# Order of the decay matmuls, and the engine of the bf16 parts, in a gated linear-attention stage

## What was changed

In the attention of the second block:

- TensorE's `arg(i + 1)` moves from the end of an iteration to just behind the scores, ahead of the weighted sum of i - 1; and its four matmuls go mask, rows, mask, rows instead of mask, mask, rows, rows.
- ScalarE's `decay_exp(i + 1)` moves ahead of `numerator(i - 1)`, and the evictions of the late transposes (`turned`, in iterations 2 to 9) move to the end of the iteration.
- the second half's `three_parts`, ten small operations, move from GpSimd (five in iteration 12, five in 13) to VectorE, right behind the scan in iteration 12 and ahead of `maximum`. The first half's parts were on VectorE already.

```diff
--- before.py
+++ after.py
@@ -1380,18 +1380,6 @@
         g = self.EARLY + (i - 2) // 2
         return g if i % 2 == 0 and self.EARLY <= g < 16 else None
 
-    def three_parts(self, w, hf, kind):
-
-        s, e, rest = self.s, w.e, self.gates[:, hf, 0] if kind else self.t1[:, hf]
-        n = 10 * hf + 5 * kind
-        w.wait_ge(s["scan"], 8 * hf + 7)
-        for i in range(3):
-            w.wait_ge(s["parts"], n + 2 * i)
-            e.tensor_copy(self.parts[:, hf, kind, i, :], rest).then_inc(s["parts"], 1)
-            if i < 2:
-                w.wait_ge(s["parts"], n + 2 * i + 1)
-                e.tensor_tensor(rest, rest, self.parts[:, hf, kind, i, :], ALU.subtract).then_inc(s["parts"], 1)
-
     def kt_landed(self, w, p):
         w.wait_ge(self.s_ctx[p % 3], 16 * (p // 3 + 1))
 
@@ -1526,7 +1514,6 @@
                 w.wait_ge(s["qt_sb"], 2 * self.EARLY)
             for b in range(2):
                 e.matmul(psum[:, 2 + b, :], self.ident16[:, :], self.mask16[:, :, :].rearrange("p n t -> p (n t)"), start=True, stop=False)
-            for b in range(2):
                 r = e.matmul(psum[:, 2 + b, :], self.a_row[0:35, p % 2, :], self.m_row[0:35, p % 2, b].rearrange("r n t -> r (n t)"),
                              start=False, stop=True)
             r.then_inc(s["arg"], 1)
@@ -1574,6 +1561,8 @@
             made = self.late_group(i - 2)
             if made is not None:
                 gates(made)
+            if i + 1 < self.NP:
+                arg(i + 1)
             if 0 <= i - 1:
                 weighted(i - 1)
             if made is not None:
@@ -1583,8 +1572,6 @@
                     turn(self.late_group(i - n), n)
             if i == 14:
                 columns(1)
-            if i + 1 < self.NP:
-                arg(i + 1)
             if i == 24:
                 self.fw.pe_rows(w, 7)
             if i == 26:
@@ -1669,14 +1656,10 @@
         for i in range(self.NP + 13):
             if self.late_group(i - 2) is not None:
                 gates(self.late_group(i - 2))
-            if 0 <= i - 1 < self.NP:
-                numerator(i - 1)
-            for n in range(2):
-                if self.late_group(i - n) is not None:
-                    turned(self.late_group(i - n), n)
             if i + 1 < self.NP:
                 decay_exp(i + 1)
             if 0 <= i - 1 < self.NP:
+                numerator(i - 1)
                 square(i - 1)
             if 0 <= i - 11 < self.NP:
                 next_normed(i - 11)
@@ -1692,6 +1675,9 @@
                 self.fw.act_normalise(w, 3, self.minus)
             if i == self.NP + 11:
                 self.fw.act_cast(w, 1)
+            for n in range(2):
+                if self.late_group(i - n) is not None:
+                    turned(self.late_group(i - n), n)
             if i == 11:
                 log_forget(1)
             if i == 14:
@@ -1735,6 +1721,18 @@
             w.wait_ge(s["scan"], 8 * hf + 6)
             e.tensor_scalar(self.t1[:, hf], gf, -1.0, None, ALU.mult).then_inc(s["scan"], 1)
 
+        def three_parts(hf):
+
+            w.wait_ge(s["scan"], 8 * hf + 7)
+            for kind, rest in ((0, self.t1[:, hf]), (1, self.gates[:, hf, 0])):
+                n = 10 * hf + 5 * kind
+                for i in range(3):
+                    w.wait_ge(s["parts"], n + 2 * i)
+                    e.tensor_copy(self.parts[:, hf, kind, i, :], rest).then_inc(s["parts"], 1)
+                    if i < 2:
+                        w.wait_ge(s["parts"], n + 2 * i + 1)
+                        e.tensor_tensor(rest, rest, self.parts[:, hf, kind, i, :], ALU.subtract).then_inc(s["parts"], 1)
+
         def maximum(hf):
             e.tensor_tensor(self.t2[:, hf], self.cs[:, hf], self.gates[:, hf, 1], ALU.add).then_inc(s["scan"], 1)
 
@@ -1799,8 +1797,7 @@
                 log_forget(0)
             if b == 41:
                 scan(0)
-                self.three_parts(w, 0, 0)
-                self.three_parts(w, 0, 1)
+                three_parts(0)
                 maximum(0)
         for i in range(self.NP + 13):
             if i < self.NP:
@@ -1832,6 +1829,7 @@
                 log_forget(1)
             if i == 12:
                 scan(1)
+                three_parts(1)
                 maximum(1)
             if i in (22, 23):
                 self.fw.dve_max(w, i - 22)
@@ -1879,8 +1877,6 @@
                 factor((i - 3) // 2)
             if 0 <= i - 4 < self.LAST:
                 scaled(i - 4)
-            if i in (12, 13):
-                self.three_parts(w, 1, i - 12)
             for q, (first, size) in enumerate(sh.GROUPS[3]):
                 if first + size == 2 * (i - 6) + 2:
                     next_moments(q)
```

## What the kernel has to compute

```python
log_fg = jax.nn.log_sigmoid(fg)
cs = jnp.cumsum(log_fg, axis=2)
log_fg_mat = jnp.where(ltr, cs - jnp.swapaxes(cs, 2, 3), -jnp.inf)
log_D = log_fg_mat + jnp.swapaxes(ig, 2, 3)
max_log_D = jnp.max(log_D, axis=-1, keepdims=True)
D = jnp.exp(log_D - max_log_D)
C = (qk / jnp.sqrt(DH)) * D
normalizer = jnp.maximum(jnp.abs(jnp.sum(C, axis=-1, keepdims=True)), jnp.exp(-max_log_D))
h = jnp.einsum('bhst,bhtd->bhsd', C / (normalizer + EPS), vh)
# h is then normalised per head and scaled; x = x + tanh(g_xattn[1]) * out
```

## The kernel as it stood

| what | value |
|---|---|
| time, median of 3 runs | 1333.7 us (1331.4 to 1335.25) |
| the profiled execution | 1333.7 us, span 1331.9 us |
| busy over the span | TensorE 90%, VectorE 84%, ScalarE 76%, GpSimd 64% |
| 1000 to 1030 us, of 30 | TensorE 29.79, VectorE 26.95, granted clock 1.00 |
| 1030 to 1060 us, of 30 | TensorE 24.21, VectorE 24.37, granted clock 0.83 |
| 1060 to 1090 us, of 30 | TensorE 27.21, VectorE 27.14, granted clock 0.95 |
| 1090 to 1120 us, of 30 | TensorE 24.92, VectorE 29.65, granted clock 0.89 |

### Its profile

One profiled execution on the slowest core, in us unless ns is written; L12 is line 12 of the kernel. 1 busy time (PEld: TensorE's weight loads), 2 busy tenths in 40 slices (PEclk: granted clock), 3 DMA queues, 4 the chain that ended last, 5 costly groups with the idle time before them and its releaser, 6 DMA issues.

```text
span 1331.9 us, 30875 instructions
## 1 busy us (share of the span) xinstructions
PE 1196.4 (90%) x11617; PEld 857.2 (64%) x11672; DVE 1113.9 (84%) x1814; ACT 1016.5 (76%) x1741; POOL 848.5 (64%) x1330
## 2 busy tenths in 40 slices
PE   4699999999999999999977999995799888489898
PEld 3367777777777777777644666664678666244476
DVE  3488988999898889888878899984658799889898
ACT  2387888888888878888747999996455566699897
POOL 2157786867778687777783888875117686888000
PEclk9999999999999999999988999999999799699999
DMA  8676767868776786776300000001655363067199
GB/s 152 119 154 125 140 135 149 146 124 159 126 151 134 145 143 120 132 129 122 103 13 1 1 2 1 1 1 42 187 139 132 85 179 94 0 272 297 43 402 378
DMA packets 124964, 165.71 MB, mean 124 GB/s; under 512 B 47362, under 2 KB 78210, under 8 KB 120450
## 3 DMA queue, kind: packets, MB, share of 16 engines
q1 hardware_dynamic: 124048, 162.95, 51.3%
q10 hardware_dynamic: 768, 0.79, 0.5%
HBM read 76.07 MB, written 35.65 MB: 84 GB/s over the span
## 4 chain that ended last, share of the span: by engine, by line
PE 49%; DVE 14%; POOL 14%; ACT 12%; issue 5%; DMA 3%; SPq 1%; ACTq 0%; DVEq 0%; POOLq 0%
PE psum L591 8%; PE psum L606 7%; PE psum L578 4%; PE psum L566 4%; ACT f_gelu L2164 4%; PE psum L1045 3%; PE psum L636 3%; PE psum L618 3%; POOL rs L911 3%; ACT f_gelu L2156 3%; PE psum L1080 2%; PE psum L543 2%; PE psum L1553 2%; POOL a_fac L1863 2%; PE psum L553 2%
## 5 line engine op out<-in xcount | busy, mean ns | idle before, releaser
L719 ACT ACTIVATE exp_t<-psum 128x512 f32<-128x512 f32 x512 | 278.6, 599 | 105.8 <-PE psum L591 105.8
L791 DVE TENSOR_REDUCE neg_max<-psum 128x8 f32<-128x1024 f32 x256 | 312.6, 1221 | 30.6 <-PE psum L578 22.8
L911 POOL TENSOR_TENSOR rs<-rs,minus_half 128x16 f32<-128x16 f32 x64 | 187.8, 2935 | 5.0
L591 PEld LDWEIGHTS psum<-q_stack,k_stack 50*128 50x128 f32 x2048 | 134.2, 187 | 76.2 <-ACT exp_t L719 41.7
L591 PE MATMUL psum<-q_stack,k_stack 50*128 50x128 f32 x2048 | 170.5, 286 | 1.2 <-ACT exp_t L719 1.2
L606 PE MATMUL psum<-exp_t,v_pad 128*32 128x256 f32 x2048 | 137.9, 387 | 0.4 <-ACT o_nt L729 0.4
L578 PE MATMUL psum<-k_stack,q_stack 48*128 48x256 f32 x1024 | 118.4, 308 | 18.9 <-DVE neg_max L791 15.7
L1045 PE MATMUL psum<-f_w,f_xqt 128*128 128x512 bf16 x482 | 117.9, 386 | 11.3 <-DVE f_hid L1197 3.4
L106 DVE BATCH_NORM_STATS2 norm_stats<-x_state 128x6 f32<-128x256 f32 x256 | 102.0, 412 | 27.3 <-POOL x_state L1284 15.8
L903 POOL TENSOR_TENSOR sq<-u 128x256 f32<-128x256 f32 x64 | 39.3, 614 | 109.0 <-DVE u L812 109.0
L1863 POOL TENSOR_TENSOR a_fac<-a_fac,a_expo 128x16 f32<-128x16 f32 x16 | 52.0, 3247 | 74.5 <-DVE a_fac L1769 74.1
(11 more groups left out here) (239 smaller groups left out, 3039.1 us busy)
## 6 DMA issues: line engine op xcount, KB each, us to landing
k_stack<-k_hi SPq DMA_DIRECT2D x252, 128.0 KB, 4.3
g_scratch<-f_gelu SPq DMA_DIRECT2D x18, 1024.0 KB, 4.6
k_stack<-k_lo SPq DMA_DIRECT2D x126, 128.0 KB, 4.5
f_gelu<-g_scratch SPq DMA_DIRECT2D x12, 1024.0 KB, 11.4
ctx_t<-in_ctx_t SPq DMA_DIRECT2D x32, 256.0 KB, 4.9
x_state<-in_x SPq DMA_DIRECT2D x16, 512.0 KB, 6.3
v_in<-in_ctx SPq DMA_DIRECT2D x32, 256.0 KB, 3.8
v_scratch<-v_in SPq DMA_DIRECT2D x32, 256.0 KB, 4.4
```

Of the source, the lines that this page charges most:

```text
L591: r = e.matmul(psum[:, 2 + j, o:o + P], self.k_st[rows, b // 2 % self.NK, pair // 2 % 2, pair % 2, i, pair // 4, b % 2, :], self.q_st[rows ...
L719: e.activation(self.prob[:, n % 3, j].rearrange("p n w t -> p (n w t)"), psum[:, 2 + j, :], ACT.Exp).then_inc(s["exp"], 1)
L791: e.tensor_reduce(self.negm[:, b % 2, :, :, 2 * u:2 * u + 2].rearrange("p j w n -> p j n w"), psum[:, 0:2, :].rearrange("p j (n w k) -> p ...
L911: e.tensor_tensor(self.rs[:, i], self.rs[:, i], self.expo[:, :], ALU.pow).then_inc(s["pool"], 1)
```

## Measured

The kernel now needs 0.53% more time.

The changed kernel takes 1340.9 us in the median (1339.28 to 1341.74, four runs), against 1333.99 us (1331.4 to 1335.25, four runs) for the kernel before: ratio 1.0053, 95% interval 1.0035 to 1.0072, some 7 us slower. The profiled execution took 1340.51 us with a span of 1338.4 us.

A forecast was written before the change was run, and what follows sets the result against it. TensorE was taken to bound the loop to about 1030 us, VectorE behind it, a stall between. Stall -7.3, parts +2.8 and switches +2.6 gave -1.9, rounded to 2: 1331.7 us, 8 in 10 between 1324.5 and 1339.

The forecast's parts named there:

- the price of the order: TensorE in the loop: about four more 128-row/35-row weight switches a pair, 0.2 us unhidden in 13 TensorE-bound pairs, 2.6 us.
- the stall: At pair 16, TensorE idles 4.20 us for the second half's parts; pairs 13 to 21 lose 7.3 us, all regained.
- TensorE bounds the loop up to about 1030 us, VectorE behind it: In the changed loop, two engines bound in turn, with a stall between; VectorE hides the switch cost behind TensorE's stretch.
- The parts on VectorE cost 2.8 us: Behind VectorE's scan, the second half's ten operations add 2.8 us, ending near 1039 instead of 1046.
- The strongest way to slower: Each switch shows 0.1 us or more, 0.4 to 0.5 us in all 32 pairs: 13 to 16 us, about 1343 us.
- Its other half: VectorE's longer block lets TensorE's clock fall, reaching the slower side in part; no separate size given.

## Afterwards

### Why the prediction was wrong

The main cause of the slower time is the new order on TensorE in the first twelve steps of the loop over the pairs, most of which TensorE bounds: they take 62.30 us instead of 56.40. (A step is the distance between the starts of VectorE's combining product for one pair and the next.) With the order changed and the parts left on GpSimd the whole kernel took 1343.35 us beside 1334.77 us. The forecast was a small gain, 1331.7 us, where the change measured 1340.9 us. Two terms of the forecast's sum failed: the price of the order, put at 2.6 us and measured at 5.9, and the stall, put at 7.3 us and measured at 4.6. Either alone turns the sign: with the measured order and the other terms as forecast the sum is +1.4 us, with the measured stall +0.8.

- **TensorE bounds the loop up to about 1030 us, VectorE behind it.** Right in the main. Nine of the first twelve steps grew with TensorE's work, and those from pair 21 to 31 took 53.87 us against 53.89: there VectorE hides the new order. But VectorE was busy all through the steps to pair 8 and, before, to pair 12: the former stayed at 4.77 us and the latter did not grow.
- **The parts on VectorE cost 2.8 us.** Right: the step from pair 12 to 13 grew from 6.58 to 9.47 us, 2.89 more. With this part of the change alone it grew to 9.46.
- **The stall at pair 16 (TensorE idle for 4.20 us until the rows of the parts have landed) costs 7.3 us, and all of it comes back.** The stall went, as foretold, but 4.6 us came back. Pairs 13 to 21 take 40.40 us without it, 5.05 a step; the forecast had taken eight steps of 4.71. That step was read off one pair, while three of these eight steps take 5.2 to 5.8 us without any stall. In each of the three one small VectorE operation takes 1.15 to 1.19 us (the same operations take 0.17 to 0.22 at other times), and it ends within 0.1 us of the end of a 1.27 us product on GpSimd. The same is seen in the kernel before at the step to pair 12 (1.30 us instead of 0.17), which fell from 5.90 to 4.78 us in the changed kernel. That the two engines hold each other up there is read from the ends of these rows; no run tested it. With the parts alone moved, the kernel gained 1.85 us in its loop (2.88 paid, 4.58 had back, 0.15 elsewhere) and took 1333.43 us beside 1334.77; the forecast had put this at 4.5 us.
- **The order costs 0.2 us in each of 13 pairs.** This is the term with the largest miss. The price of switching between 128-row and 35-row weights was named rightly, its size was not, and two more costs of the order were not in the sum: 0.52 us in a plain step (4.25 to 4.77) and 0.95 in a step with a gate group (5.74 to 6.69; 1.47 in one of the four), 5.9 us up to pair 12 instead of 2.6. Without the step to pair 12, which fell by 1.1 us for another reason, it is 7.0. Three things make up the cost. The alternation of 35-row and 128-row weights costs 0.21 us a step, measured by interleaving alone (4.25 to 4.46). The place between scores and weighted sums costs 0.30 (4.55 with the old grouping at the new place): before, the 64-row scores began within the 35-row product (starts at 986.90 and 986.89), an overlap that the forecast did not reckon with, and now the scores stand between 128-row work on both sides. The last row product and the scores took 1.20 us together before and take 0.32 + 1.10 us apart now, 0.22 of these 0.30. And in four steps the gate matmuls wait 0.38 us for ScalarE, because their eviction moved behind the square; with the evictions put back ahead of it the four steps fell by 0.44 to 0.45 us each and the loop by 1.75 us. That the move of these evictions could cost something, the forecast left out.
- **The strongest way to slower was 1343 us, through 0.4 to 0.5 us in all 32 pairs.** The measured time lies near it, but not by its sum. The size was nearly right and the extent wrong: 0.52 us a step, but only while TensorE bounds. Its other half, a fall of TensorE's clock behind the longer VectorE block, did not come: the granted clock of 1030 to 1060 us is 1.00, where it was 0.83.

The sum of what was measured in the loop is 5.90 + 2.89 - 4.60 - 0.02 = 4.2 us. The profiled executions differ by 6.5 us of span and the medians by 6.9; 2.7 us of the former had come up before the loop's first combining product (973.40 and 976.10 us), nearly all in code that is the same in both. Of these, 2.0 us arise between 45 and 60 us, where TensorE comes to full pace later: the same four matmuls take 0.50 us at 50.21 us before and still 0.80 us at 49.97 us in the changed kernel. Over the eight kernels profiled, with the same code there, the three in which this group took 0.50 us began the loop at 973.40 to 974.01 us, the five in which it took 0.80 us at 974.32 to 977.59 us. Why the full pace comes later in some was not settled, nor whether it is tied to the change; all five hold the interleaved argument matmuls, though these stand 900 us behind. The loop's 4.2 us, or 0.31%, lies just under the interval of the measured ratio, 0.35% to 0.72%.

What makes a switch dear was tested by itself. With the row product of the changed kernel run over 128 partitions instead of 35, the added ones being zero, the starts of the argument matmuls moved from 0.32 us apart to between 0.21 and 0.23, each weight load began with the matmul ahead of it and no longer 0.32 us behind that start, and the kernel took 1336.54 us beside 1335.29 us of the kernel before, where the changed one was 1.0053 times as long. The Trainium skill, page "TensorEngine Tiling (Array Packing)", Key Properties, says that "Changing tiling mode (not just tile) drains the TensorE"; the traces agree, with 0.10 us a switch here. They also show a change of rows that is cheap: from the 35-row product to 64-row scores (986.89, then 986.90 us) there was no gap. Whether the chip takes these two for the same mode no run here tested.

### What to carry to other kernels

On the engine that bounds a stretch, look at the distances between starts and not at idle time: a matmul stream can be busy all through and still lose 12% of a step. Group matmuls by their number of weight rows, or, as helped here, fill a short product up with zero rows so that it matches its neighbours, and keep small-row products next to each other, where they may overlap. When a stall is priced, take the undisturbed length of the same pairs, not of one quiet pair; and when an instruction is moved down its engine's order, ask who waits for it: here 0.6 us of ScalarE work moved behind a square cost 0.44 us in each of four steps.

### What the runs showed of the hardware that was not expected

- A 35-row bf16 product over 512 columns takes no less time than the 128-row one: starts 0.21 to 0.23 us apart over 128 rows, and 0.22 in a run of 35-row ones. Beside 128-row work the short one is the slower, at 0.32.
- The overlap at the old place saves time: the first two of the 64-row score matmuls start at 986.90 us, beside a 35-row product that starts at 986.89 and ahead of the last one at 987.11; with the argument moved away from them, all 16 run behind the work ahead, 1.10 us to the next start. The last row product and the scores take 1.42 us instead of 1.20.
- Moving an argument product earlier made it meet the DMA of its rows: between 975 and 1030 us no such wait stands in the kernel before, one of 0.4 us in the changed kernel, and three of 1.6 us together with the 128-partition product, whose TensorE had become faster while the DMA instructions stayed the same.
